# The second attention's layer norm in feature halves, its chunks two by two, and value steps and fillers moved

## The diff under test

- The moves ahead of attention two: on ScalarE one value copy and one key copy go ahead of the load of the Exp table, and the high queries ahead of a key copy; on TensorE half steps of `values1` move to earlier places. In the first projection stage, four value steps come one place earlier (`VALUES_AT`).
- The low query blocks go from GpSimd to VectorE, and chunk 0's passes are reordered: the low query's come last.
- Chunks two by two: two scores steps, then two values products. The last chunk's exponential and clamp are done in halves, and the bias terms of `delta` come behind the last values. Two loads of expert weights wait for three chunks of scores more.
- The layer norm runs on 128 partitions x 128 features, one feature half on each 64 partitions, with small copies across the halves to join the statistics. What needs only `x` and beta (`x_beta`, its mean taken off) is made beside chunks 3 to 6. The transpose takes the normalised rows without their mean, in one instruction; the last variance, for the experts' norm, is taken behind it.
- Fillers: one in front of the output product is dropped, and `KEEP` goes from 6 to 4.

Buffers, semaphores and the order of the input rows that follow from this are left out here.

```diff
@@ -39,7 +39,7 @@
 XT_AT = 6
-VALUES_AT = {3: (2,), 4: (3,), 6: (4,), 7: (5,), 9: (6,), 10: (7,), 11: (8,)}
+VALUES_AT = {3: (2,), 4: (3,), 5: (4,), 6: (5,), 8: (6,), 9: (7,), 10: (8,)}
 ABS_AT = (8, 10)
...
@@ -72,7 +72,8 @@
 WARM = 10
-KEEP = 6
+BESIDE = (3, 4, 5, 6)
+KEEP = 4
...
@@ -424,7 +430,7 @@
                 elif i:
-                    sp.wait_ge(s1_done, 3 * i - 1)
+                    sp.wait_ge(s1_done, 3 * i + 2)
                 load_w1(EARLY + i // 2, i % 2)
...
@@ -473,12 +479,9 @@
             inverse_root(2)
-            pool.wait_ge(q1_split, 1)
-            for o in range(KC):
-                pool.tensor_tensor(qb_lo[:, o], q1_lo[:, o, :].unsqueeze(1).broadcast_to([P, HR, S]),
-                                   eye4[:, :].unsqueeze(2).broadcast_to([P, HR, S]), ALU.mult).then_inc(qbl_ready, 1)
-            inverse_root(3)
-            pool.wait_ge(var_ready, 6)
+            pool.wait_ge(var_ready, 4)
+            pool.tensor_tensor(rstd3[:, :], var3[:, :], mhalf[:, 0:1], ALU.pow).then_inc(rstd_ready, 1)
+            pool.wait_ge(var_ready, 5)
             pool.tensor_tensor(root2[:, :], var2[:, :], mhalf[:, 0:1], ALU.pow).then_inc(rstd_ready, 1)
...
@@ -624,9 +627,9 @@
                     ).then_inc(it_copied, 1)
+            values1_out(2)
+            keys1_high(1)
             act.preload_act_table(ACT.Exp)
-            keys1_high(1)
-            values1_out(2)
             keys1_high(2)
...
@@ -639,10 +642,10 @@
             act.copy(xnT[:, :, 0, :], ps[4][:, 0:KC * TP].rearrange("p (c s) -> p c s", c=KC)).then_inc(xt_copied, 1)
-            keys1_high(4)
             for o in range(KC):
                 act.wait_ge(q1_done, o + 1)
                 act.activation(q1_hi[:, o, :], ps[4 + o][:, 0:S], ACT.Identity, bias=bq1[:, o:o + 1]).then_inc(q1_ready, 1)
+            keys1_high(4)
             values1_out(5)
...
@@ -652,8 +655,9 @@
                 b = 2 * (c % PSETS)
-                act.activation(p[:CH, c % PSETS], psum[:CH, b:b + 2, 0:KC * QR], ACT.Exp,
-                               bias=e_bias[:, c:c + 1], scale=e_scale[:, c:c + 1]).then_inc(exp1_done, 1)
+                for r0, r1 in ((0, 2),) if c < NC - 1 else ((0, 1), (1, 2)):
+                    act.activation(p[:CH, c % PSETS, r0:r1], psum[:CH, b + r0:b + r1, 0:KC * QR], ACT.Exp,
+                                   bias=e_bias[:, c:c + 1], scale=e_scale[:, c:c + 1]).then_inc(exp1_done, 1)
...
@@ -936,12 +940,13 @@
             keys1(3)
+            values1(4, 0, 1)
             for m in range(2):
                 pe.wait_ge(zq_ready, m + 1)
                 for j in range(2):
                     mm = pe.transpose(psb[ZT_BANKS[m]][:, j * P:(j + 1) * P], zq[:, (2 * m + j) * P:(2 * m + j + 1) * P], identb[:, :])
                 mm.then_inc(zt_done, 1)
-            values1(4, 0, 1)
+            values1(4, 1, 2)
             pe.wait_ge(w3_ready, 3)
...
@@ -950,8 +955,8 @@
             mm.then_inc(down_done, 1)
-            values1(4, 1, 2)
             keys1(4)
+            values1(5, 0, 1)
...
@@ -963,7 +968,7 @@
                 mm.then_inc(q1_done, 1)
-            values1(5)
+            values1(5, 1, 2)
             pe.wait_ge(ones1_set, 1)
...
@@ -971,21 +976,27 @@
                     pe.wait_ge(exp1_done, c - PSETS + 1)
-                for o in range(KC):
-                    for m, (k, qq) in enumerate(((k1_hi, qb_hi), (k1_lo, qb_hi), (k1_hi, qb_lo))):
-                        if c == 0:
-                            pe.wait_ge((qbh_ready, qbh_ready, qbl_ready)[m], o + 1)
-                        for r in range(2):
-                            rows = slice(r * TP, (r + 1) * TP)
-                            mm = pe.matmul(ps[2 * (c % PSETS) + r][:CH, o * QR:(o + 1) * QR], k[rows, o, c * CH:(c + 1) * CH],
-                                           qq[rows, o].rearrange("p h s -> p (h s)"), start=m == 0, stop=m == 2)
+                passes = [(o, m) for o in range(KC) for m in range(3)]
+                if c == 0:
+                    passes = [(0, 0), (0, 1), (1, 0), (1, 1), (0, 2), (1, 2)]
+                for o, m in passes:
+                    k, qq = ((k1_hi, qb_hi), (k1_lo, qb_hi), (k1_hi, qb_lo))[m]
+                    if c == 0:
+                        pe.wait_ge((qbh_ready, qbh_ready, qbl_ready)[m], o + 1)
+                    for r in range(2):
+                        rows = slice(r * TP, (r + 1) * TP)
+                        mm = pe.matmul(ps[2 * (c % PSETS) + r][:CH, o * QR:(o + 1) * QR], k[rows, o, c * CH:(c + 1) * CH],
+                                       qq[rows, o].rearrange("p h s -> p (h s)"), start=m == 0 and (c > 0 or o == 0), stop=m == 2,
+                                       skip_group_check=c == 0)
                 mm.then_inc(s1_done, 1)
             def values1_product(c):
                 pe.wait_ge(p1_ready, c + 1)
-                for j in range(H1 // HR):
+                for j in (0, 2, 1, 3):
                     o, r1 = divmod(j, 2)
+                    if c == NC - 1 and j == 1:
+                        pe.wait_ge(p1_ready, NC + 1)
                     for r in range(HR):
...
@@ -1007,20 +1018,18 @@
             for c in range(NC):
-                if c + 2 < NC:
+                if c % 2 == 0 and c + 2 < NC:
                     scores1(c + 2)
-                if c == NC - 1:
-
-                    pe.wait_ge(k1_lo_ready, 2 * NSB)
-                    pe.wait_ge(bv1_ready, 1)
-                    delta([ones[:1, :TP]], lambda c, cols: bo[:1, cols], True, False)
-                    delta([bv1_cols[:, j, :] for j in range(H1 // HR)], lambda c, cols: wo1[:, c, cols], False, False)
+                    scores1(c + 3)
                 values1_product(c)
+            pe.wait_ge(k1_lo_ready, 2 * NSB)
+            pe.wait_ge(bv1_ready, 1)
+            delta([ones[:1, :TP]], lambda c, cols: bo[:1, cols], True, False)
+            delta([bv1_cols[:, j, :] for j in range(H1 // HR)], lambda c, cols: wo1[:, c, cols], False, False)
             second = w2[:, 0, :, :].rearrange("p k n -> p (k n)")
-            pe.wait_ge(exp1_done, NC)
+            pe.wait_ge(exp1_done, NC + 1)
             pe.wait_ge(w2_in[0], 32)
-            keep_clock(1, 0, second)
             pe.wait_ge(oc_ready, 1)
...
@@ -1028,7 +1037,8 @@
-            columns_of_tokens(4)
+            pe.wait_ge(xn_ready, 4)
+            pe.transpose(ps[4][:, 0:P], xs[:, :], ident[:, :]).then_inc(xt_done, 1)
             keep_clock(1, 0, second[:, 0:H])
...
@@ -1364,22 +1374,37 @@
             tokens_over_root(2)
-            dve.wait_ge(l1_in, 16)
-
-            ch.link(dve.tensor_scalar(rs[:, :], rs_raw[:, :], 0.0, 0.3, ALU.max, ALU.min))
-            ch.link(dve.tensor_tensor(rs2[:, :], rs[:, :], rs[:, :], ALU.mult))
-            dve.tensor_scalar(gamma[:, :], gamma[:, :], gate[:TP, 1:2], rs[:, 0:1], ALU.mult, ALU.mult)
-            dve.scalar_tensor_tensor(out=x_beta[:, :], in0=beta[:, :], scalar=gate[:TP, 1:2], in1=x[:, :],
-                                     op0=ALU.mult, op1=ALU.add)
-            keys1_low(4)
+            def query_blocks(to, src, o):
+
+                return dve.tensor_tensor(to[:, o], src[:, o, :].unsqueeze(1).broadcast_to([P, HR, S]),
+                                         eye4[:, :].unsqueeze(2).broadcast_to([P, HR, S]), ALU.mult)
+
             for o in range(KC):
                 dve.wait_ge(q1_ready, o + 1)
+                query_blocks(qb_hi, q1_hi.bitcast(F32), o).then_inc(qbh_ready, 1)
                 ins = dve.scalar_tensor_tensor(out=q1_lo[:, o, :], in0=ps[4 + o][:, 0:S], scalar=bq1[:, o:o + 1],
                                                in1=q1_hi[:, o, :].bitcast(F32), op0=ALU.add, op1=ALU.subtract)
-            ins.then_inc(q1_split, 1)
+            ch.link(ins)
             for o in range(KC):
-                dve.tensor_tensor(qb_hi[:, o], q1_hi[:, o, :].bitcast(F32).unsqueeze(1).broadcast_to([P, HR, S]),
-                                  eye4[:, :].unsqueeze(2).broadcast_to([P, HR, S]), ALU.mult).then_inc(qbh_ready, 1)
+                query_blocks(qb_lo, q1_lo, o).then_inc(qbl_ready, 1)
+            keys1_low(4)
+
+            def beside_attention(n):
+
+                if n == 0:
+                    dve.wait_ge(l1_in, 16)
+                    ch.link(dve.tensor_scalar(rs[:, :], rs_raw[:, :], 0.0, 0.3, ALU.max, ALU.min))
+                    dve.tensor_tensor(rs2[:, :], rs[:, :], rs[:, :], ALU.mult)
+                    dve.tensor_scalar(gamma[:, :], gamma[:, :], gate[:, 1:2], rs[:, 0:1], ALU.mult, ALU.mult)
+                elif n == 1:
+                    ch.link(dve.scalar_tensor_tensor(out=x_beta[:, :], in0=beta[:, :], scalar=gate[:TP, 1:2], in1=x[:, :],
+                                                     op0=ALU.mult, op1=ALU.add))
+                elif n == 2:
+                    ch.link(dve.bn_stats(stats[:, :], x_beta[:, :]))
+                    ch.link(dve.bn_aggr(mv[:, :], stats[:, :]))
+                else:
+                    for k in range(2):
```

(79 more changed lines are left out.)

## The program it belongs to

```python
x = x + tanh(g_ffn[0]) * L0_ffn(_layernorm(x))
# layer 1, attention (16 heads of 16): hs = _layernorm(x), at = ctx
q, k, v = proj(hs, Wq, bq), proj(at, Wk, bk), proj(at, Wv, bv)
probs = softmax(clip(where(attend, clip(q k^T * scale, -50, 50), -1e4), -50, 50))
delta = rs * nan_clean((probs @ v) @ Wo.T + bo)
mu = delta.mean(-1); var = mean((delta - mu) ** 2, -1)
delta = (delta - mu) / sqrt(var + 1e-5) * ln_gamma + ln_beta
x = x + tanh(g_xattn[1]) * delta
# layer 1, experts: two shared, 32 routed of which a token takes 6
xf = _layernorm(x)
gates = top6(softmax(xf @ router_w + router_b))
x = x + tanh(g_ffn[1]) * (mean of shared(xf) + sum of gates * expert(xf))
```

## The kernel as it stood

| what | before |
|---|---|
| median of 3 runs (lowest to highest) | 194.51 us (194.36 to 195.66) |
| profiled execution, its own time | 193.15 us |
| its span on the slowest core (all cores) | 191.0 us (188.4 to 191.0) |
| TensorE busy in the span | 180.1 us (94%) |
| VectorE busy | 120.0 us (63%) |
| ScalarE busy | 93.0 us (49%) |
| GpSimd busy | 41.4 us (22%) |
| TensorE's granted clock, mean by core | 0.997 to 1.0 |
| chain that ended last | TensorE 70%, VectorE 12%, ScalarE 6%, issue 4%, GpSimd 4%, DMA 2% |

### One profiled run, no edit

The page is one execution under the profiler, slowest core; times in us unless marked ns, Lnnn a source line. Parts: engine busy times, 40 slices in busy tenths (PEclk is TensorE's granted clock), DMA queues, the critical chain, the costliest instruction groups (busy, mean ns, idle before and its releaser), DMA issues.

```text
span 191.0 us, 3662 instructions; the slowest of 8 cores (188.4 to 191.0 us)
## 1 busy us (share of the span) xinstructions
PE 180.1 (94%) x1471; PEld 133.1 (70%) x1471; DVE 120.0 (63%) x321; ACT 93.0 (49%) x143; POOL 41.4 (22%) x47
## 2 busy tenths in 40 slices
PE   7999979989999999999999997999989989999993
PEld 7588755558877898989989776778867644235661
DVE  0577887499979978858732576776533465784202
ACT  3582647098857677757716237335967200111220
POOL 0017987368810430000500100012000002000000
PEclk9999999999999999999999999999999999999999
DMA  6899999200000692989239993076554075000000
GB/s 150 229 278 335 325 316 189 65 2 5 0 0 0 139 284 73 322 249 322 97 101 266 289 325 97 0 188 136 148 185 117 3 188 217 2 3 0 0 3 12
DMA packets 16652, 27.04 MB, mean 142 GB/s; under 512 B 849, under 2 KB 11979, under 8 KB 16252
## 3 DMA queue, kind: packets, MB, share of 16 engines
q1 hardware_dynamic: 16202, 26.49, 47.7%
q10 hardware_dynamic: 434, 0.32, 0.9%
HBM read 26.75 MB, written 0.06 MB: 140 GB/s over the span
## 4 chain that ended last, share of the span: by engine, by line
PE 70%; DVE 12%; ACT 6%; issue 4%; POOL 4%; DMA 2%; DVEq 0%
PE psum L803 10%; PE psum L700 8%; PE psum L1073 6%; PE psum L1048 6%; PE psum L816 5%; PE psum L980 5%; PE psum L750 4%; PE psum L880 4%; PE psum L764 3%; PE psum L991 3%; PE psum L894 2%; DMA w_raw<-in_w_kv 2%; PE psum L833 2%; PE psum L723 2%; PE psum L1059 2%
## 5 line engine op out<-in xcount | busy, mean ns | idle before, releaser
L803 PE MATMUL psum<-probsT,v 125*128 125x224 f32 x96 | 22.7, 363 | 0.1
L453 POOL TENSOR_TENSOR k_r<-k_var,minus_half 125x4 f32<-125x4 f32 x12 | 14.1, 1175 | 20.8 <-DVE k_var L1170 20.7
L803 PEld LDWEIGHTS psum<-probsT,v 125*128 125x128 f32 x96 | 16.3, 190 | 1.7 <-issue 0.9
L750 PE MATMUL psum<-kT_hi_lo,qT_hi 128*112 128x500 f32 x48 | 17.0, 405 | 0.2 <-DVE s_max L1214 0.2
L700 PE MATMUL psum<-w_hi,ctx_hi 128*125 128x512 f32 x40 | 16.9, 423 | 0.0
L580 ACT COPY probsT<-psum 125x448 f32<-125x448 f32 x17 | 9.0, 532 | 15.6 <-PE psum L816 15.5
L1214 DVE CUSTOM_DVE_ANT_0 probs<-psum,mask 112x500 f32<-112x500 f32 x24 | 15.8, 674 | 1.4 <-issue 1.4
L700 PE MATMUL psum<-w_lo,ctx_hi 128*125 128x512 f32 x40 | 15.8, 395 | 0.0
L700 PE MATMUL psum<-w_hi,ctx_lo 128*125 128x512 f32 x40 | 15.8, 395 | 0.0
L442 POOL TENSOR_TENSOR rstd<-var,minus_half 64x1 f32<-64x1 f32 x4 | 2.4, 599 | 58.2 <-DVE var L1104 58.2
L655 ACT ACTIVATE p<-psum,m_exp_bias,m_exp_scale 125x896 f32<-125x896 f32 x12 | 13.0, 1099 | 4.1 <-PE psum L980 4.1
(11 more groups left out here) (226 smaller groups left out, 398.3 us busy)
## 6 DMA issues: line engine op xcount, KB each, us to landing
e_w<-in_e_w SPq DMA_DIRECT2D x10, 512.0 KB, 6.4
e_w<-in_e_w SPq DMA_DIRECT2D x6, 768.0 KB, 12.4
wq<-in_L_Wq SPq DMA_DIRECT2D x1, 2048.0 KB, 15.0
wo<-in_L_Wo SPq DMA_DIRECT2D x4, 512.0 KB, 8.1
e_b<-in_e_b SPq DMA_DIRECT2D x2, 748.0 KB, 8.6
e_w<-in_e_w SPq DMA_DIRECT2D x2, 640.0 KB, 12.5
ctx_raw<-in_ctxT SPq DMA_DIRECT2D x5, 250.0 KB, 8.5
w_raw<-in_w_kv SPq DMA_DIRECT2D x4, 256.0 KB, 6.5
```

Source lines behind the costliest of these rows:

```text
L453: pool.tensor_tensor(r, kvar[:, c % SLOTS, :], mhalf[:CH, 0:NKV], ALU.pow).then_inc(kr_ready, 1)
L750: mm = pe.matmul(ps[m % 3][:TT, 0:SB], qq[:, 2 * u:2 * u + 2, :].rearrange("p h s -> p (h s)"), kT[:, u // 2, part, n * SB:(n + 1) * SB], ...
L803: mm = pe.matmul(ps[6 + gk % 2][:, 0:QG], V[:CH, c, gk * HD:(gk + 1) * HD], pT[:, r % 2, cc, :], start=c == 0, stop=c == NC - 1)
```

## Timing with the edit

Run time went down by 3.7%.

The kernel after took 187.41 us in the median of four runs (186.76 to 188.58), the kernel before 194.55 us beside it: the ratio is 0.963, with a 95% interval of 0.956 to 0.969. The forecast was 192.4 us with a range of 190.6 to 194.2; the gain is 7.1 us where 2.1 us were counted.

The account below looks back on a forecast made before the run. The prediction took one dependent chain to bound the kernel: the feed-forward stage, attention two (TensorE the limit inside) and the layer norm. Its terms, 0 + 1.1 + 1.5 - 0.5 = 2.1 us gained, gave 192.4 us, range 190.6 to 194.2.

Parts of the forecast that it names:

- So I count nothing here: Feed-forward stage ahead of attention two: about 0.7 us from the moved copy, offset by VectorE's query blocks, counted as 0.
- Moving a ScalarE copy ahead of the Exp table load: Ahead of attention two: TensorE idles 1.07 us for this copy; moving it was counted to gain about 0.7 us.
- VectorE's making all four query blocks: Ahead of attention two: VectorE also takes GpSimd's low blocks, so the first values end no earlier than before.
- TensorE stays the limit, two by two or not: Inside attention two: TensorE sets the pace whether or not chunks go in pairs; no gain was counted for this.
- The end of attention two: Bias products run beside VectorE's normalising instead of ahead of the last values, about 0.3 us longer than it; about 1.1 us gained.
- The layer norm: Behind attention two: first operation to transpose falls from 5.71 us to an estimated 4.2 us, 1.5 us less.
- The gates: Behind the norm: the second variance follows the normalised rows, so gates come about 0.5 us later, counted as a loss.
- The slower side that was named: Query blocks hold first scores over 1 us more than counted, norm no shorter: 195.2 us; slower by over 1%: chance 0.08.

## Looking back

### Why the forecast of the change was wrong

**The main cause.** The kernel gained 7.1 us, and the largest part of it is that TensorE's idle time ahead of attention two went: its waits of 0.29 us and more there, from 12 us on, add up to 3.5 us in before and 0.7 in after (core 0 of each). Of the 6.05 us by which the median core reaches its last matmul earlier, 3.45 are there before the first scores of attention two. The forecast had this stretch at nothing. The sum as measured: 3.45 ahead of attention, 1.55 in it, 1.5 in the norm, less 0.5 at the gates; as forecast: 0, 1.1, 1.5 and 0.5.

**"So I count nothing here"**, said of the stretch ahead of attention two, is the step that failed. Three things lie in it:

- The first projection was never looked at, since the title speaks of attention two. Five value steps that come one place earlier fill two idles of TensorE (1.17 and 1.00 us in the trace of before). At the queries' transposes the kernel leads by 1.85 us, and the lead stays within 0.05 us of that through all of attention one. With only these steps put back, the kernel took 189.4 us against 187.5 us beside it; there the granted clock in that stage was 0.81, only the second idle came back, and the median core lost 1.1 us at the transposes and 0.95 at the last matmul.
- Moving a ScalarE copy ahead of the Exp table load was forecast at 0.7 us and brought 1.0: TensorE waited 1.08 us for the copy in before and waits 0.29 us for VectorE there in after, and at the next matmuls that both kernels have in the same place the lead is 2.85 us. The moved half steps of values fill a further wait of 0.32 us for VectorE. One half step of six matmuls stood behind attention two's query projection and stands ahead of it now; so the growth of the lead from 2.75 us at that projection to 3.45 at the first scores is this half step, done earlier, and no gain of its own. No run tests this stretch apart.
- VectorE's making all four query blocks was to eat the gain up. It gave back 0.4 us: chunk 0's scores take 1.27 us to the start of chunk 1's where they took 0.88, with a wait of 0.25 us for the low blocks, and the lead is 3.05 us behind chunk 1's. The forecast priced the blocks by the two of before, 1.05 us. Of those, the one that began before GpSimd's took 0.38 us and the other, with GpSimd's beside it, 0.75; in after VectorE makes them alone, and each takes 0.38 to 0.39 us. The Trainium skill, GPSIMD Engine Reference, section Specifications, says that GpSimd's SBUF interfaces are shared with VectorE and that instructions with two SBUF inputs contend for them; these blocks are such instructions, and the trace agrees.

**"TensorE stays the limit, two by two or not"**, said of attention two, held, and the conclusion that taking its chunks in pairs changes nothing did not. TensorE's own work got shorter: two chunks take 2.41 us in pairs and 2.72 one by one, and with each chunk's halves interleaved, a kernel that only doubles the changes between scores and values, the stage grew by 3.35 us. A change costs some 0.16 us. Around it the weight load does not run ahead; timeline of after, core 0:

```profile
140.15 0.18 PEld L988 LDWEIGHTS psum<-q_blocks_hi,k1T_hi 64*125 64x125 f32 x2
140.15 0.37 PE L988 MATMUL psum<-q_blocks_hi,k1T_hi 64*125 64x224 f32 x2
140.25 0.19 PEld L988 LDWEIGHTS psum<-q_blocks_hi,k1T_lo 64*125 64x125 f32 x2
140.36 0.27 PE L988 MATMUL psum<-q_blocks_hi,k1T_lo 64*125 64x224 f32 x2
```

The first scores after values start with their weight load, the next have theirs 0.11 us ahead. The Trainium skill, TensorE: Matmul & The Clock Gate, section The mechanism, says that a weight load overlaps a running matmul only when their row groups differ. The trace agrees at the change, where scores, which take the array's two row halves in turn, follow values on 125 rows. It does not agree in the projections of the same trace, where both matmul and load take all 128 rows: at 121.96 us the next load starts with the running matmul, and the measurement decides. So the price of a change is shown, and what makes it up is not.

**The weight loads** were in the diff and in no term of the forecast. They are a condition of the gain: with these three loads put back alone the kernel took 190.9 us against 187.5, since TensorE then stalled on all eight cores for its program. The pairs and the value steps alone in the kernel before brought nothing (194.2 us against 193.6), and with the loads moved the same kernel took 191.4 us. These 3.4 and 2.7 us cannot be added to the other parts: one by one with early loads, as before had it, the stalls were 0.19 to 0.90 us on six of eight cores.

**The end of attention two** went as forecast in part: the bias products ran beside VectorE's normalisation. They were to last 0.3 us longer than it; they ended 0.21 us before it, and the output product waited 0.46 us for VectorE. The lead grew by 1.55 us from the first scores to the output product; 1.1 was counted for the end alone. Taken core by core, that stretch lasts 22.5 us in before and 20.6 in after (medians of the eight cores). In the kernel after run again, where fewer cores stalled, it lasts 20.3, and 21.3 with only the chunks put back one by one. So 1.0 us belongs to the pairs, and the 1.2 us that one by one gains over before belong to the end of attention two and the moved loads together, less the 0.4 for the query blocks; these were not run apart.

**The layer norm** was right: 4.23 us from its first operation to the transpose against an estimate of 4.2, and 5.71 before. From the output product to the router it is 5.33 us on the median core in after and 6.83 in before, and 6.81 in both kernels that take the pairs and value steps without the new norm. **The gates** were right too: their transpose gave back 0.5 us of the lead. The slower side that was named, query blocks that hold the first scores by over 1 us, came at 0.4 us; its 195.2 us would have needed 1.3 by the forecast's own sum.

### What to carry to other kernels

Go through a diff by its edits, not by its title: give each one a row and a price, small constants such as a place in a list or a wait's count above all, and sum what they do to the engine that sets the order. A program that one engine runs through faster needs its instruction blocks sooner, so look at what the data queues carry then, and keep several large loads from being under way at once. Price an operation by a row in which nothing ran beside it.

### What the runs showed of the hardware

- A block of TensorE's program (16,384 bytes) can come in late behind data on the DMA engines, and TensorE then stands for 1.3 to 2.7 us, shown as issue. The Trainium skill, Runtime: NRT & Kernel Launch, section Instruction fetch mechanics, says that crossing a 16 KiB boundary is "mostly hidden"; with two or three 512 KB loads under way at once it was not on any of eight cores, and the measurement decides. With the same loads one behind the other, two cores of eight stalled in the kernel after run again, by 0.2 to 0.9 us.
- A stall of that length can bring the clock down to its lower level of 1.2 GHz behind it: after 2.16 us of idle in after, core 1, the granted clock was 0.52 in the next 3.4 us, and 24 scores matmuls took 2.79 us in place of 1.50.
- Changing between matmuls on the array's row halves (scores) and matmuls on 125 rows (values) cost 0.16 us each time.
- In the later runs the granted clock was 0.81 in part of the first projection on all cores, and the unchanged kernel after reached the queries' transposes 1.7 us later (47.65 against 45.95) and its last matmul 1.15 us later (181.25 against 180.10). What set this clock is not shown.
